# Four graph layers with residual norms: dense rounds that alternate between two pairs of banks, and two norms without a mean

**Trace summary.** The page is one execution under the profiler, slowest core; times in us unless marked ns, Lnnn a source line. Parts: engine busy times, 40 slices in busy tenths (PEclk is TensorE's granted clock), DMA queues, the critical chain, the costliest instruction groups (busy, mean ns, idle before and its releaser), DMA issues.

```text
span 2411.1 us, 11874 instructions
## 1 busy us (share of the span) xinstructions
PE 814.4 (34%) x2563; PEld 407.9 (17%) x2563; DVE 1424.4 (59%) x1928; ACT 327.4 (14%) x428; POOL 1383.5 (57%) x1261
## 2 busy tenths in 40 slices
PE   9657888701000530000017777750000890000000
PEld 2123444301000210000003333320000660000000
DVE  9955666578120349944979999999507425384000
ACT  0055444410000001200020000001100230000000
POOL 7877777788677710773037775000870058437776
PEclk9879999955555765555555555555555895555555
DMA  3285333331000010101021221001001010100000
GB/s 99 73 341 169 104 108 104 95 136 54 1 14 2 13 57 34 27 11 59 0 77 40 44 47 41 19 8 54 10 13 55 34 30 7 61 16 24 25 24 19
DMA packets 74625, 129.55 MB, mean 54 GB/s; under 512 B 32541, under 2 KB 57758, under 8 KB 72166
## 3 DMA queue, kind: packets, MB, share of 16 engines
q1 hardware_dynamic: 24214, 69.63, 7.6%
q0 software_dynamic: 40064, 18.67, 5.4%
q10 hardware_dynamic: 10320, 40.98, 4.7%
HBM read 61.47 MB, written 57.58 MB: 49 GB/s over the span
## 4 chain that ended last, share of the span: by engine, by line
POOL 32%; DVE 29%; issue 16%; PE 11%; DMA 6%; ACT 5%; DVEq 1%; SPq 0%; POOLq 0%; ACTq 0%; PEldq 0%
POOL bufG L648 8%; POOL out L626 7%; POOL landing L653 6%; POOL cand_feeders L648 4%; PE ps L730 4%; DVE bufB L1924 3%; DVE bufB L1317 2%; DVE bufN L1936 2%; DVE bufA L1297 2%; DVE stats L1273 1%; POOL xd L636 1%; PE ps L781 1%; POOL messages L653 1%; DVE bufN L1266 1%; PE ps L788 1%
## 5 line engine op out<-in xcount | busy, mean ns | idle before, releaser
L648 POOL DMA_INDIRECT bufG<-edge_table,x_src_i x138 | 183.8, 1332 | 455.5 <-DMA edge_table<-xd 288.5
L881 PE MATMUL ps<-w2c_sb,bufN 65*128 65x384 f32 x392 | 266.3, 864 | 166.7 <-DVEq L1935 81.7
L614 POOL DMA_INDIRECT ring_rows<-edge_table,ring_idx x196 | 190.4, 972 | 190.5 <-DMA ring_idx<-src_slot_i 129.6
L626 POOL DMA_INDIRECT out<-ring_rows,ring_idx x196 | 198.6, 1013 | 119.0 <-DMA ring_rows<-xd 61.0
L636 POOL DMA_INDIRECT xd<-in_x,dst_i x196 | 222.2, 1134 | 65.4 <-issue 62.9
L614 POOL DMA_INDIRECT ring_rows<-node_records,ring_idx x196 | 202.5, 1033 | 61.4 <-issue 61.4
L881 PEld LDWEIGHTS ps<-w2c_sb,bufN 65*128 65x128 f32 x392 | 124.6, 331 | 307.3 <-issue 194.6
L653 POOL DMA_INDIRECT landing<-bufG,x_own_i x138 | 150.1, 1088 | 42.1 <-issue 42.1
L798 PE MATMUL ps<-bufB,link_f 128*128 128x32 f32 x10 | 3.2, 412 | 446.1 <-DVE bufB L1317 446.1
L1402 DVE TENSOR_TENSOR xs<-xs,bufG 128x1344 f32<-128x1344 f32 (+1 forms) x15 | 22.0, 1465 | 222.6 <-DMA bufG<-landing 222.2
L1035 ACT ACTIVATE bufA<-xd 128x1344 f32<-128x1344 f32 (+1 forms) x20 | 25.0, 1248 | 786.1 <-DVE xd L1339 786.1
(11 more groups left out here) (436 smaller groups left out, 2226.6 us busy)
## 6 DMA issues: line engine op xcount, KB each, us to landing
bufB<-in_x ACTq DMA_DIRECT2D x27, 512.0 KB, 3.4
out<-bufB ACTq DMA_DIRECT2D x25, 512.0 KB, 3.0
edge_table<-xd SPq DMA_DIRECT2D x12, 672.0 KB, 3.0
bufG<-landing SPq DMA_DIRECT2D x12, 672.0 KB, 6.0
node_records<-bufA SPq DMA_DIRECT2D x4, 1700.0 KB, 6.9
node_records<-bufG SPq DMA_DIRECT2D x4, 1700.0 KB, 10.1
bufN<-in_wt_cols ACTq DMA_DIRECT2D x30, 224.0 KB, 3.5
bufG<-in_x SPq DMA_DIRECT2D x4, 1600.0 KB, 11.6
```

Of the source, the lines that this page charges most:

```text
L614: pool.indirect_dma_start(ring_rows[:, h, c * width:(c + 1) * width], None, table, bass.IndirectOffsetOnAxis(ap=ring_idx[:, h, c:c + 1], a ...
L626: pool.indirect_dma_start(table, bass.IndirectOffsetOnAxis(ap=ring_idx[:, h, c:c + 1], axis=0), ring_rows[:, h, c * width:(c + 1) * width] ...
L648: pool.indirect_dma_start(dest(c), None, table, bass.IndirectOffsetOnAxis(ap=idx[:, c:c + 1], axis=0)).then_inc(landed, 16)
L881: mm(ps[:, k % 6, 0:R_DIM], hid[s][:, c * P:(c + 1) * P], w2c_sb[:], start=True, stop=True).then_inc(r_ready, 1)
```

**Timings so far.**

| what | value |
| --- | --- |
| median of three executions | 2422.08 us |
| the profiled execution, its time / its span | 2412.87 / 2411.1 us |
| PE busy | 814.4 us (34%) |
| DVE busy | 1424.4 us (59%) |
| ACT busy | 327.4 us (14%) |
| POOL busy | 1383.5 us (57%) |
| chain that ended last | POOL 32%, DVE 29%, issue 16%, PE 11%, DMA 6%, ACT 5% |

**Reference program.**

```python
x = _layernorm(x + _L0_gnn_ref(x, src, dst))          # 10 steps of propagation
x = _layernorm(x + _L1_gnn_ref(x, attn_w, src, dst))  # softmax attention over a node's edges
x = _layernorm(x + _L2_gnn_ref(x, weight, rel, ...))  # radial network times spherical harmonics
x = _layernorm(x + _L3_gnn_ref(x, edge_index, W1, b1, W2, b2))   # relu(gcn(x)), then gcn
...
def _layernorm(x, axis=-1, eps=1e-05):
    m = jnp.mean(x, axis=axis, keepdims=True)
    v = jnp.var(x, axis=axis, keepdims=True)
    return (x - m) / jnp.sqrt(v + eps)
```

**Modification.** Dense rounds: the two hidden halves share one pair of banks (2 and 3) one after the other, instead of having a pair each. The sums of even rounds go to banks 4 and 5, those of odd rounds to 6 and 7. The turn-back, the square, the variance and the scaled output of a round are issued one round later, and its store two rounds later. Norms: the norm after the attention layer and the last one skip reduction, scaling and subtraction of the mean; for the last one the second weight matrix and its bias are the centred ones.

```diff
             def dense_graph(i, u, first, ahead):
+                def hidden(a, ready):
+                    for half in range(2):
+                        ins = mm(ps[:, 2 + half, :], gw1_sb[:, a * P:(a + 1) * P],
+                                 dyt[u][:, half * 512:(half + 1) * 512], start=True, stop=True)
+                    ins.then_inc(ready, 1)
                 pe.wait_ge(d_yt, i + 1)
-                for a in range(2):
-                    for half in range(2):
-                        ins = mm(ps[:, 2 + 2 * a + half, :], gw1_sb[:, a * P:(a + 1) * P],
-                                 dyt[u][:, half * 512:(half + 1) * 512], start=True, stop=True)
-                ins.then_inc(d_hid, 1)
+                if not first:
+                    pe.wait_ge(d_relu_v, i)
+                hidden(0, d_hid)
+                if not first:
+                    dense_back(i - 1, 1 - u)
                 if ahead:
                     dense_turn(i + 1, 1 - u)
                 pe.wait_ge(d_relu_a, i + 1)
-                pe.wait_ge(d_relu_v, i + 1)
-                if not first:
-                    pe.wait_ge(d_done, i)
+                hidden(1, d_hid1)
+                if not isinstance(i, int) or i >= 2:
+                    pe.wait_ge(d_done, i - 1)
                 for half in range(2):
                     cols = slice(half * 512, (half + 1) * 512)
-                    mm(ps[:, 6 + half, :], id_sb[:], dyt[u][:, cols], start=True, stop=False)
-                    mm(ps[:, 6 + half, :], gw2c_sb[:, 0, :], dh0[:, cols], start=False, stop=False)
-                    ins = mm(ps[:, 6 + half, :], gw2c_sb[:, 1, :], dh1[:, cols], start=False, stop=True)
+                    mm(ps[:, 4 + 2 * u + half, :], id_sb[:], dyt[u][:, cols], start=True, stop=False)
+                    mm(ps[:, 4 + 2 * u + half, :], gw2c_sb[:, 0, :], dh0[:, cols], start=False, stop=False)
+                pe.wait_ge(d_relu_v, i + 1)
+                for half in range(2):
+                    cols = slice(half * 512, (half + 1) * 512)
+                    ins = mm(ps[:, 4 + 2 * u + half, :], gw2c_sb[:, 1, :], dh1[:, cols], start=False, stop=True)
                 ins.then_inc(d_sum, 1)
-                pe.wait_ge(d_st, i + 1)
-                for b in range(DW // P):
-                    ins = nc.tensor.transpose(ps[:, 6 + b // 4, (b % 4) * P:(b % 4 + 1) * P],
-                                              dst_t[:, b * P:(b + 1) * P], id_sb[:])
-                ins.then_inc(d_back, 1)
...
             def dense_dve(i, u, first, ahead):
                 dve.wait_ge(d_hid, i + 1)
-                V.tensor_scalar(dh1, ps[:, 4:6, :].rearrange("p a b -> p (a b)"), gb1_sb[:, 0:1], 0.0,
-                                ALU.add, ALU.max).then_inc(d_relu_v, 1)
                 if ahead == 2:
                     dense_center(i + 2, u)
-                    dense_variance(i + 2)
-                    dense_scale(i + 2, u)
+                if not first:
+                    dense_variance4(i - 1)
+                dve.wait_ge(d_hid1, i + 1)
+                V.tensor_scalar(dh1, ps[:, 2:4, :].rearrange("p a b -> p (a b)"), gb1_sb[:, 0:1], 0.0,
+                                ALU.add, ALU.max).then_inc(d_relu_v, 1)
+                if not first:
+                    dense_out(i - 1, 1 - u)
+                if ahead == 2:
+                    dense_variance(i + 2)
+                    dense_scale(i + 2, u)
...
             def layer_norm(y, tmp, signal=None, before=None, in_turn=False, mean=True):
...
+                    if not mean:
+                        dve.sem_inc(centered, 1)
+                        return
                     yc = y[:, cols]
                     w = cols.stop - cols.start
                     link(V.tensor_reduce(lnv[:, cols], yc, AX.X, ALU.add))
...
-            layer_norm(xd[:], A_jd, parts_ready)
+            layer_norm(xd[:], A_jd, parts_ready, mean=False)
...
-            layer_norm(xd[:], A_jd, state_ready, before=result, in_turn=True)
+            layer_norm(xd[:], A_jd, state_ready, before=result, in_turn=True, mean=False)
```

More of the change, by code:

```diff
@@ L410, in gnn_kernel @@
         (d_cent, d_sq, d_var, d_rstd, d_y, d_turned, d_yt, d_hid, d_relu_a, d_relu_v, d_sum, d_sq4, d_var4, d_rstd4,
-         d_done, d_vdone, d_ln, d_ln4, d_st, d_back) = (sem(n) for n in (
+         d_done, d_vdone, d_hid1, d_ln, d_ln4, d_st, d_back) = (sem(n) for n in (
              "d_cent", "d_sq", "d_var", "d_rstd", "d_y", "d_turned", "d_yt", "d_hid", "d_relu_a", "d_relu_v", "d_sum",
-             "d_sq4", "d_var4", "d_rstd4", "d_done", "d_vdone", "d_ln", "d_ln4", "d_st", "d_back"))
+             "d_sq4", "d_var4", "d_rstd4", "d_done", "d_vdone", "d_hid1", "d_ln", "d_ln4", "d_st", "d_back"))
         m_t = sem("m_t")
@@ L762, in dense_turn, with dense_back @@
                 ins.then_inc(d_turned, 1)
-            def dense_graph(i, u, first, ahead):
-                pe.wait_ge(d_yt, i + 1)
-                for a in range(2):
-                    for half in range(2):
-                        ins = mm(ps[:, 2 + 2 * a + half, :], gw1_sb[:, a * P:(a + 1) * P],
-                                 dyt[u][:, half * 512:(half + 1) * 512], start=True, stop=True)
-                ins.then_inc(d_hid, 1)
+            def dense_back(i, u):
+                pe.wait_ge(d_st, i + 1)
+                for b in range(DW // P):
+                    ins = nc.tensor.transpose(ps[:, 4 + 2 * u + b // 4, (b % 4) * P:(b % 4 + 1) * P],
+                                              dst_t[:, b * P:(b + 1) * P], id_sb[:])
+                ins.then_inc(d_back, 1)
+            def dense_graph(i, u, first, ahead):
+                def hidden(a, ready):
[3 more added lines that the diff above has]
+                    ins.then_inc(ready, 1)
+                pe.wait_ge(d_yt, i + 1)
+                if not first:
[3 more added lines that the diff above has]
+                    dense_back(i - 1, 1 - u)
                 if ahead:
@@ L775, in dense_graph @@
                 pe.wait_ge(d_relu_a, i + 1)
-                pe.wait_ge(d_relu_v, i + 1)
-                if not first:
-                    pe.wait_ge(d_done, i)
+                hidden(1, d_hid1)
+                if not isinstance(i, int) or i >= 2:
+                    pe.wait_ge(d_done, i - 1)
                 for half in range(2):
                     cols = slice(half * 512, (half + 1) * 512)
-                    mm(ps[:, 6 + half, :], id_sb[:], dyt[u][:, cols], start=True, stop=False)
-                    mm(ps[:, 6 + half, :], gw2c_sb[:, 0, :], dh0[:, cols], start=False, stop=False)
-                    ins = mm(ps[:, 6 + half, :], gw2c_sb[:, 1, :], dh1[:, cols], start=False, stop=True)
-                ins.then_inc(d_sum, 1)
-                pe.wait_ge(d_st, i + 1)
-                for b in range(DW // P):
-                    ins = nc.tensor.transpose(ps[:, 6 + b // 4, (b % 4) * P:(b % 4 + 1) * P],
-                                              dst_t[:, b * P:(b + 1) * P], id_sb[:])
-                ins.then_inc(d_back, 1)
+                    mm(ps[:, 4 + 2 * u + half, :], id_sb[:], dyt[u][:, cols], start=True, stop=False)
[4 more added lines that the diff above has]
+                    ins = mm(ps[:, 4 + 2 * u + half, :], gw2c_sb[:, 1, :], dh1[:, cols], start=False, stop=True)
+                ins.then_inc(d_sum, 1)
             dense_turn(0, 0)
             dense_rounds(pe, dense_graph)
+            dense_back(ROUNDS - 1, 0)
             def hand_on(width, lhs=link_f, tail=None):
@@ L915, in product @@
                         ins = mm(ps[:, 6 + c // 4, (c % 4) * P + s * HID:(c % 4) * P + (s + 1) * HID], hs,
-                                 gw2_sb[:, s, s * HID:(s + 1) * HID], start=True, stop=True)
+                                 gw2c_sb[:, s, s * HID:(s + 1) * HID], start=True, stop=True)
                 ins.then_inc(m_o, 1)
@@ L978, in dense_copy, with dense_finish @@
                 A(dyt[u], flat2(ps[:, 0:2, :]), ACT.Copy).then_inc(d_yt, 1)
+            def dense_finish(i, u):
+                act_e.wait_ge(d_back, i + 1)
+                A(dsq4, flat2(ps[:, 4 + 2 * u:6 + 2 * u, :]), ACT.Square).then_inc(d_sq4, 1)
             def dense_act(i, u, first, ahead):
@@ L982, in dense_act @@
                 A(dh0, flat2(ps[:, 2:4, :]), ACT.Relu, bias=gb1_sb[:, 0:1]).then_inc(d_relu_a, 1)
+                if not first:
+                    dense_finish(i - 1, 1 - u)
                 if ahead:
@@ L985, in dense_act @@
                 if not first:
-                    act_e.wait_ge(d_done, i)
-                    act_e.dma_start(chunk(o_c, i - 1), do[1 - u]).then_inc(d_out[1 - u], 16)
+                    dense_rstd(i - 1, 2, d_var4, d_ln4, d_rstd4, 1.0 / D, epsc)
                 if ahead == 2:
@@ L990, in dense_act @@
                     dense_rstd(i + 2, 1, d_var, d_ln, d_rstd, three, eps3c)
+                if not isinstance(i, int) or i >= 2:
+                    act_e.wait_ge(d_done, i - 1)
```

(41 more changed lines are left out.)

**Predicted.** The prediction took GpSimd's gathers, issued without waiting through the dense stage, to set the end there. Its savings, 3.6 + 13.8 + 3.4 + 1 = 21.8 us, gave 2400.5 us, range 2391 to 2409.

**Outcome.** The kernel now needs 1.7% less time.

The changed kernel takes 2379.18 us (median of four, 2377.81 to 2380.89) against 2422.23 us (four runs): ratio 0.9825, 95% interval 0.9808 to 0.9842, 43 us faster. The forecast was 2400.5 us, range 2391 to 2409. In the table, the candidates' fetch is the run of 64 indirect DMAs that GpSimd issues when the node records and the second batch of own rows are through; it reads the feeders, a table that VectorE makes once its dense rounds are over and the records have come.

What follows compares the result with a forecast made beforehand.

Steps and rivals of the forecast that it cites:

- The norms: Norm after attention and last norm: dropping the mean's operations saves 13.8 us, 3.4 us before the scatter, and perhaps 1 us.
- less competition while the rows are scattered into the output: Later parts of the last norm, behind the first part that stands before the scatter: may give 1 us.
- The dense rounds' length: Dense stage: rounds near 10.8 to 11 us, stage ending 50 to 60 us earlier, mostly off the path setting the end.
- the gathers and their stalls stay: GpSimd's gathers in the dense stage: they and their stalls stay unchanged, so only 3.6 us go there.
- GpSimd's wait for the feeders: GpSimd's queue before its next fetch: the 3.58 us wait goes because the feeders will be there in time.
- The slower side: Dense stage: denser rounds cost GpSimd's issues 1 us more in about 20 rounds, giving 2421 us; slower given 0.02.

**Why the prediction was half right.**

The kernel became 43 us faster (2422.23 to 2379.18 us), in two nearly equal halves: 21.8 us with the norms changed alone, 21.1 with the dense rounds changed alone. The prediction had 18.2 us for the norms and 3.6 for the dense rounds. Most of the dense half comes from GpSimd: VectorE holds up its indirect DMAs less, and its queue is through 16.7 us earlier in the trace. An issue here is GpSimd's instruction that starts one indirect DMA; it is held when it takes longer than the undisturbed 0.94 or 0.95 us. ("<-issue" in a row is something else, idle time for which the profile shows no cause.) (The kernel before was traced twice, ahead of the prediction and once more afterwards; lengths are compared with the second trace. The candidates' fetch is a run of 64 indirect DMAs on GpSimd behind the node records; it needs the feeders, a table that VectorE makes after the dense rounds.)

**The norms: right, slightly low.** It took the mean's operations, 1.56 + 0.19 + 1.56 us a part, off the norm after attention (13.8 us) and off the first part of the last norm (3.4 us), and 1 us for less competition while the rows are scattered into the output: 18.2 us. The traces show 30.6 us shrinking to 16.4 for the first norm, so 14.2, then 3.4 to 4.2 ahead of the scatter and 2.5 to 2.8 less in the scatter. With the norms changed alone the kernel took 2398.79 us, 21.8 us less.

**The dense rounds' length: right that it is mostly off the path.** The prediction said that GpSimd's gathers run on through the stage and that VectorE would have to wait for them. It put the shorter round at 10.8 to 11 us and the stage's end 50 to 60 us earlier. In the changed kernel a round takes 10.33 us, the stage ends 73 us earlier and VectorE waits 45.63 us for node records. When two extra products made each of the 25 rounds longer, by 41.7 us in all, the time rose by only 9.7 us.

**The step that failed: "the gathers and their stalls stay".** For the dense rounds it counted 3.6 us, GpSimd's wait for the feeders. That wait belonged to one execution in which GpSimd came early; the second trace of the kernel before has none of it. Instead GpSimd's queue itself became shorter, because VectorE holds its issues up less. The row that the prediction rested on showed the hold-ups already: 44 node-record issues busy for 46.68 us are 1.06 us each, where an undisturbed one takes 0.94. With the dense rounds changed alone the kernel took 2399.46 us, 21.1 us less; that is the larger part of the missing gain.

The main cause on this side is read stretch by stretch on GpSimd, up to the end of the candidates' fetch. First and last node-record issue and last issue of the fetch (timeline; first the second trace of before, then the trace after):

```profile
213.70 0.95 POOL L614 DMA_INDIRECT ring_rows<-node_records,ring_idx  x1 [0.30 <-issue]
475.55 0.94 POOL L614 DMA_INDIRECT ring_rows<-node_records,ring_idx  x1 [0.30 <-issue]
647.01 0.94 POOL L648 DMA_INDIRECT cand_feeders<-feeders,cand_slot_i  x1 [0.30 <-issue]
```

```profile
213.36 0.95 POOL L614 DMA_INDIRECT ring_rows<-node_records,ring_idx  x1 [0.31 <-issue]
465.57 0.94 POOL L614 DMA_INDIRECT ring_rows<-node_records,ring_idx  x1 [0.30 <-issue]
630.29 0.94 POOL L648 DMA_INDIRECT cand_feeders<-feeders,cand_slot_i  x1 [0.30 <-issue]
```

The node records begin 0.3 us earlier, take 9.6 us less, and what follows them takes 6.7 us less: together the 16.7 us by which the fetch ends earlier. The traces of the two halves agree: from the first node-record issue to the end of the fetch it is 434.2 us in the second trace of before and 433.3 with the norms changed alone, 417.9 with the dense rounds changed alone and 417.9 with both. Two things make it up:

- The dense rounds hold up the 196 node-record issues for less: they are busy for 191.0 us instead of 202.2, 11.2 less (the gaps between them grow by 1.6). How a hold looks is seen in the first trace of before (timeline of VectorE and GpSimd):

```profile
373.38 1.23 DVE L1254 TENSOR_TENSOR bufB<-bufB,stats 128x1024 f32<-128x1024 f32 x1
374.03 1.39 POOL L614 DMA_INDIRECT ring_rows<-node_records,ring_idx  x1 [0.30 <-issue]
...
377.69 1.22 DVE L1262 TENSOR_TENSOR bufB<-bufB,stats 128x1024 f32<-128x1024 f32 x1 [0.74 <-ACT stats L969]
378.22 1.52 POOL L614 DMA_INDIRECT ring_rows<-node_records,ring_idx  x1 [0.30 <-issue]
```

  An issue that begins while VectorE combines two tensors of the on-chip memory ends 0.81 to 0.83 us after that operation (374.61 and 375.42; 378.91 and 379.74) instead of 0.94 us after its own start. With both operations replaced by reductions of the same length the 196 issues took 185.0 us, 0.944 each, and no hold was left. The Trainium skill, "SBUF — State Buffer", section "Who interferes with whom", says that a VectorE instruction with two inputs in SBUF contends with a GpSimd instruction that reads SBUF, and that one with a single input outside the two-port modes does not; by those rows this trace agrees, if an issue, whose column of indices lies in SBUF, counts as such a read.

- VectorE's 5.29 us clear no longer holds an issue: some 6 us. In both traces of before and in the one with the norms changed alone it falls among GpSimd's last own-row issues, and one of them takes 6.8 to 7.2 us. In the three traces with the new order it falls into the node-record issues, which the kernel issues from a loop, and all of them there take 0.94 or 0.95 us. With the clear put on ScalarE in the old kernel the time fell by 6.4 us, to 2414.24. By the Trainium skill, "SBUF — State Buffer", section "Who interferes with whom", a VectorE instruction with at most one input in SBUF does not contend with GpSimd outside the two-port modes. The clear has no input and held an own-row issue all the same; whether it ran in such a mode no run shows, and the measurement decides. Why the node-record issues escape was not found out: the loop is one difference, the moment another (the issue that was held began 0.6 to 1.0 us before the clear, the nearest one that was not began 0.03 to 0.24 us before it).

Two larger holds only changed places. In VectorE's edge stage a 10.78 us product of two tensors with a copy behind it, and then a 13.2 us scan, hold one issue each, which takes over 13.5 us. These two are candidates in the second trace of before and own rows in the trace after. So the candidates got 26.0 us shorter (104.8 to 78.8), and the own rows behind the node records 19.3 us longer (37.9 to 57.2) although the clear's hold is gone from them:

```profile
525.20 13.54 POOL L648 DMA_INDIRECT cand_feeders<-feeders,cand_slot_i  x1 [0.30 <-issue]
539.04 13.59 POOL L648 DMA_INDIRECT cand_feeders<-feeders,cand_slot_i  x1 [0.30 <-issue]
```

```profile
492.22 13.55 POOL L636 DMA_INDIRECT xd<-in_x,dst_i  x1 [0.30 <-issue]
506.07 13.59 POOL L636 DMA_INDIRECT xd<-in_x,dst_i  x1 [0.30 <-issue]
```

**The early end of the rounds is needed all the same.** In the old kernel VectorE's feeders come at most some 6 us before GpSimd asks for them (19.7 us after the end of the clear in the first trace, so at about 517.8 us in the second, where the fetch begins at 523.9; an estimate from these rows). With the old rounds kept and their two operations with two inputs replaced by reductions, which takes the holds away, the kernel gained only 2.4 us, and GpSimd then waited 27.22 us for the feeders. Both bounds lie side by side, and the change moves both: VectorE's by 73 us, GpSimd's by 16.7.

**What stays open.** The timed gain of the dense half, 21.1 us, is some 4 us above the 16.7 of the two traces, and nothing that was traced accounts for it. Between executions GpSimd's first 200 us differ by several microseconds (its first node-record issue lies at 206.4 and 213.7 us in two traces of one kernel), so two traces cannot settle that rest. The slower side that the prediction named, denser rounds that hold up GpSimd by 1 us more each, did not come: holds fell.

**What to carry to other kernels.**

When a queue runs on without waiting, do not carry its length over as a constant: look at which of its instructions are longer than the shortest, and which engine's operation ends just before each of them does; a change to that other engine shortens or lengthens the queue although no dependency joins them. Where two chains arrive within a few microseconds of each other, price a change to either by moving both. And compare the profiled execution's own time with the timed ones before a wait of 3.6 us is taken as a term.

**What the runs showed that was not expected.**

**GpSimd's issues fall into step with VectorE's rounds.** Undisturbed, an issue and its gap take 1.25 us (0.94 or 0.95 and 0.30). A round of 13.41 us holds ten of them and 0.9 us more; 12.05 us holds nine and 0.8; 10.33 us holds eight and 0.33. The holds in the 196 node-record issues, above 0.945 us each, are 17.0, 14.0 and 5.8 us over some 20 rounds, 0.85, 0.7 and 0.3 us a round. That fits a train of issues in which each round's holds make up what is missing to a whole number of issues. Counted in the traces, nearly every round has ten issues and holds of 0.79 and 1.04 us in turn, nine and 0.82, or eight and 0.29 and 0.40 in turn; with the two operations replaced by reductions a round of the old length has ten or eleven issues and next to no holds. No other length of round was tried. By this reading the gain of the shorter round is partly luck: a round a little longer than a whole number of issues is cheap, one a little shorter is dear.

**A pause in GpSimd's own-row issues that begins between about 174 and 180 us** has no cause in the profile ("issue") and differs between executions and kernels: 3.72 us in the first trace of before, 9.31 in the second, 5.41 after. It makes 5.6 of the 7.3 us by which the first profiled execution reached its node-record issues early.
